# Position bias of one cross attention moved to VectorE, and two chained layer norms computed as one

## The diff under test

Two independent edits. In the biased cross attention the identity matmul that put the bias of heads 0 to 7 into the first score bank is gone, and VectorE adds the bias in PSUM for both banks, as it did for the second. The score matmuls now start their bank themselves. In layer 3 the second pass of statistics and normalisation (norm 9) is gone: norm 8 reads x and writes straight to the tile that is transposed, and GpSimd uses variance * (1 + eps) + eps * eps in place of variance + eps, which is algebraically what the two norms give one after the other. The last norm takes the number 9.

```diff
-        def norm_pool(g, n):
+        def norm_pool(g, n, twice=False):
             for j in range(2):
                 half = slice(4 * j, 4 * j + 4)
                 g.wait_ge(var_ready, 2 * n + j + 1)
-                g.tensor_scalar(shifted[:, half], MV[:, half, 1], EPS, None, ALU.add).then_inc(own_pool, 1)
+                if twice:
+                    g.tensor_scalar(shifted[:, half], MV[:, half, 1], 1.0 + EPS, EPS * EPS, ALU.mult, ALU.add)\
+                        .then_inc(own_pool, 1)
+                else:
+                    g.tensor_scalar(shifted[:, half], MV[:, half, 1], EPS, None, ALU.add).then_inc(own_pool, 1)
...
                     if g > 0:
                         pe.wait_ge(a_sub, 2 * g - 1)
-                    if A.biased:
-
-                        pe.matmul(bank[S_BANK[0]][:, :], ident,
-                                  bias1[:, i, 0:8, :].rearrange("p h k -> p (h k)"), start=True, stop=False)
                     if g > 0:
                         pe.wait_ge(a_sub, 2 * g)
...
-                                            start=not A.biased or half == 1, stop=True)
+                                            start=True, stop=True)
...
                         v.wait_ge(a_s, 2 * g + half + 1)
-                        if A.biased and half == 1:
-                            o.link(v.tensor_tensor(scores, scores, bias1[:, i, 8:16, :], ALU.add))
+                        if A.biased:
+                            o.link(v.tensor_tensor(scores, scores, bias1[:, i, 8 * half:8 * half + 8, :], ALU.add))
                         v.tensor_reduce(m, scores, AX.X, ALU.max).then_inc(a_max, 1)
...
         def l3x_vector(v, o):
-            norm_vector(v, o, x_tile, h_tile, 8, meanwhile=lambda: latent_mask_vector(v, o))
-            v.wait_ge(normed, 9 * TILES)
-            norm_vector(v, o, h_tile, lambda t: h2[:, t, :], 9)
+            norm_vector(v, o, x_tile, lambda t: h2[:, t, :], 8, meanwhile=lambda: latent_mask_vector(v, o))
...
-            for n, src in ((7, h3), (9, h2)):
-                turn_tensor(pe, lambda t, s_=src: s_[:, t, :], n, banks=(0, 1) if n == 9 else (2, 3))
+            for n, src in ((7, h3), (8, h2)):
+                turn_tensor(pe, lambda t, s_=src: s_[:, t, :], n, banks=(0, 1) if n == 8 else (2, 3))
...
-            norm_vector(v, o, x_tile, h_tile, 10)
+            norm_vector(v, o, x_tile, h_tile, 9)
...
-                    norm_pool(g, 8)
-                    norm_pool(g, 9)
+                    norm_pool(g, 8, twice=True)
```

More of the change, by code:

```diff
@@ L1667, in l3f_tensor @@
         def l3f_tensor(pe):
-            turn_tensor(pe, h_tile, 10)
+            turn_tensor(pe, h_tile, 9)
             for r in range(2 * CHUNKS):
@@ L1766, in _ @@
                 elif k == 6:
-                    norm_pool(g, 8)
-                    norm_pool(g, 9)
+                    norm_pool(g, 8, twice=True)
                     l3x_pool(g)
                 elif k == 7:
-                    norm_pool(g, 10)
+                    norm_pool(g, 9)
                 end_layer(g, k)
```

## The computation

```python
# layer 1, cross attention: 16 heads of 8 features, 64 queries and 64 keys per batch
scores = einsum('bhqd,bhkd->bhqk', Q, K) / sqrt(8)
dist = query_pos[:, :, None] - key_pos[:, None, :]
scores = scores - slopes[None, :, None, None] * dist[:, None, :, :]
m = max(scores, axis=-1)
e = exp(scores - m)
attn = e / (1.0 + sum(e, axis=-1))
...
# layer 3, cross attention: x goes in already layer-normed, and is normed again
def _layernorm(x, eps=1e-05):
    return (x - mean(x)) / sqrt(var(x) + eps)
latents = _layernorm(x)
ln = layernorm(latents, ln_l_g, ln_l_b)      # the same formula, then * g + b
q = ln @ W_q
kv = concatenate([xn @ W_kv, ln @ W_kv], axis=1)
```

## Baseline

| what | value |
|---|---|
| time, median of 3 runs | 556.59 us (555.97 to 557.12) |
| profiled execution: its own time / its span | 557.34 us / 555.5 us |
| TensorE matmul (PE), busy | 427.2 us (77% of the span) |
| TensorE weight load (PEld) | 285.6 us (51%) |
| VectorE (DVE) | 351.0 us (63%) |
| ScalarE (ACT) | 208.4 us (38%) |
| GpSimd (POOL) | 186.6 us (34%) |
| mean granted TensorE clock | 0.883 of full speed |
| biased cross attention, 112 to 150 us: PE / DVE busy of 38 us | 36.66 / 30.25 us, granted clock 1.00 |

### Its profile

How to read it: one execution, slowest core, us unless ns; L and a number is a source line. 1 busy time by engine, 2 the same in 40 slices (tenths; PEclk the granted TensorE clock), 3 DMA queues, 4 the chain that set the end, 5 groups by cost and what they waited for, 6 DMA issues and landing times. The chain is left out here.

```text
span 555.5 us, 10972 instructions
## 1 busy us (share of the span) xinstructions
PE 427.2 (77%) x4300; PEld 285.6 (51%) x4302; DVE 351.0 (63%) x1050; ACT 208.4 (38%) x467; POOL 186.6 (34%) x186
## 2 busy tenths in 40 slices
PE   4556876999859868988986778598479989558866
PEld 1523754455526446666665664255334477346525
DVE  5556884277742358777778646488646754499362
ACT  0174660254303456454453220365022313255231
POOL 3200663333011378667774433920200011310010
PEclk9876798699967999999998889899778999688869
DMA  8600000000000000000000000000100000000001
GB/s 337 289 0 1 1 2 0 2 1 2 3 1 0 0 2 3 1 3 2 2 2 2 2 2 1 0 4 2 38 2 0 0 2 0 2 0 1 0 1 38
DMA packets 5062, 10.43 MB, mean 19 GB/s; under 512 B 530, under 2 KB 3730, under 8 KB 4628
## 3 DMA queue, kind: packets, MB, share of 16 engines
q1 hardware_dynamic: 5012, 9.74, 4.6%
HBM read 9.21 MB, written 0.52 MB: 18 GB/s over the span
## 5 line engine op out<-in xcount | busy, mean ns | idle before, releaser
L209 POOL TENSOR_SCALAR var_eps<-mean_var 128x4 f32<-128x4 f32 x22 | 5.4, 245 | 193.8 <-DVE mean_var L194 193.8
L928 POOL TENSOR_TENSOR scratch<-scratch,probs 128x512 f32<-128x512 f32 x32 | 40.3, 1269 | 24.0 <-ACT scratch L917 24.0
L897 PE MATMUL bank<-HT,pack 128*128 128x256 f32 x128 | 37.7, 401 | 3.3 <-ACT scratch L917 2.8
L767 DVE TENSOR_REDUCE rowmax<-bank 128x8 f32<-128x512 f32 x32 | 22.0, 687 | 25.2 <-PE bank L640 24.8
L218 PE MATMUL bank<-pack,H 128*128 128x128 f32 x56 | 16.0, 435 | 28.2 <-DVE H L202 27.9
L225 ACT COPY HT<-bank 128x512 f32<-128x512 f32 x14 | 8.1, 586 | 76.9 <-PE bank L218 76.8
L983 DVE TENSOR_REDUCE rowmax<-bank 128x8 f32<-128x512 f32 x32 | 21.9, 685 | 20.5 <-PE bank L1081 20.5
L1005 DVE TENSOR_TENSOR probsT<-bank,probs 128x512 f32<-128x512 f32 x32 | 20.5, 682 | 19.2 <-PE bank L1118 19.2
L744 ACT ACTIVATE probs<-probs 128x512 f32<-128x512 f32 x32 | 20.3, 634 | 26.5 <-DVE probs L771 26.5
L218 PEld LDWEIGHTS bank<-pack,H 128*128 128x128 f32 x56 | 9.8, 177 | 35.9 <-issue 26.6
L1202 POOL TENSOR_TENSOR QT<-probsT 128x256 f32<-128x256 f32 x32 | 22.6, 728 | 12.5 <-DVE probsT L1005 12.5
(11 more groups left out here) (323 smaller groups left out, 1113.3 us busy)
## 6 DMA issues: line engine op xcount, KB each, us to landing
pack<-in_pack SPq DMA_DIRECT2D x1, 2048.0 KB, 10.6
pack<-in_pack SPq DMA_DIRECT2D x1, 1736.0 KB, 15.1
pack<-in_pack SPq DMA_DIRECT2D x1, 1163.5 KB, 17.4
pack<-in_pack SPq DMA_DIRECT2D x1, 576.5 KB, 5.2
X<-in_x SPq DMA_DIRECT2D x1, 512.0 KB, 4.3
ctxT<-in_ctxt SPq DMA_DIRECT2D x1, 512.0 KB
pack<-in_pack SPq DMA_DIRECT2D x1, 512.0 KB, 11.4
QT<-in_ctx SPq DMA_DIRECT2D x1, 512.0 KB
```

Source lines behind the costliest of these rows:

```text
L767: v.tensor_reduce(m, scores, AX.X, ALU.max).then_inc(a_max, 1)
L897: ins = pe.matmul(out[:, 0:2 * P], W("e_k" if kind == "K" else "e_q", P * i, P), HT[:, 2 * P * q:2 * P * q + 2 * P], start=True, stop=True)
L928: g.tensor_tensor(qx[:, q % 2, i].rearrange("p b (s k) -> p b s k", s=2), qs[q_count(n) % 2].rearrange("p (b k) -> p b k", b=4)[:, :, None ...
```

## Forecast, written ahead of the run

The prediction took layer 3 as bound by the path through two norms, the biased attention by TensorE in middle tiles and the dependent chain at the ends. 556.6 - 6.1, attention worth nothing, gave 550.5 us, between 548.7 and 552.6.

## Timing with the edit

New time over old: 0.9894, so faster.

The changed kernel takes 550.68 us (median of 4 runs, 549.83 to 552.50) against 556.76 us of the kernel before beside it. The ratio is 0.9894 with a 95% interval of 0.9874 to 0.9915, which is 4.7 to 7.0 us less. The profiled execution took 551.25 us, with a span of 549.5 us.

What follows compares the result with a forecast made beforehand.

Steps and rivals of the forecast that it cites:

- A norm lies whole on the path: Start of layer 3: with one norm, the write of the tile TensorE waits for begins 6.1 us earlier.
- The limit of the middle tiles passes from TensorE to VectorE: Biased attention, middle: TensorE falls to 5.1 us, VectorE rises to 5.7; four full tiles gain about 0.4 us each, 1.6 us.
- In filling and draining VectorE's chain sets the pace: Biased attention, three filling and draining intervals: the added 0.69 us lies on the scores-maximum-subtraction chain, about 2.1 us lost.
- The first tile gains 1.3 us net: Biased attention, start: a 2.05 us bias matmul at the low clock gives way to a 0.69 us addition.
- Longer waits leave TensorE at the low clock for about a tile: Biased attention, early: longer waits may keep TensorE at the low clock a tile more, about 0.8 us back.
- The sum forecast for the attention: Biased attention: gains and losses make -0.8 us, the low clock gives about 0.8 back, so worth nothing.
- The strongest way to the other side: Biased attention: waits hold TensorE at 1.2 GHz, 5.1 us becomes about 10, kernel near 580 us; slower had chance 0.04.

## Looking back

### Why the prediction was right

The main cause of the measured 6 us (550.68 against 556.76 us, 4.7 to 7.0 us less) is the layer norm that is gone from the start of the layer 3 attention. With the single norm alone the kernel took 549.4 and 550.4 us in two jobs; with the bias move alone it took 557.0 us, no difference (ratio 1.0008, 0.9982 to 1.0034). That interval leaves room for a cost of the bias move of up to about 2 us.

- **A norm lies whole on the path, 6.1 us.** Right. From the residual addition to the first write of the tile for TensorE the trace has 10.55 us before and 4.40 after, 6.15 us. Up to the reciprocal further on, 5.85 us of it were left. A third norm put in cost 7.0 us (5.8 to 8.1), 5.94 of them in that stretch. GpSimd waits for VectorE's statistics, VectorE for GpSimd's power operation (the 1/sqrt), and TensorE stood idle 5.07 us in the kernel before until it could transpose the result.
- **The limit of the middle tiles passes from TensorE to VectorE, 6.13 to 5.7 us, 1.6 us over four tiles.** Right: 5.64 us. In the profiled execution three intervals between the scores of two tiles gave 0.57, 0.49 and 0.49 us, 1.55 us; in a second execution a fourth gave 0.36. Putting the identity matmul back beside VectorE's additions brought 6.12 us again; leaving the bias of these heads out altogether gave 5.27 us.
- **In filling and draining VectorE's chain sets the pace, and the added 0.7 us lies on it in three places, 2.1 us.** Right: from the scores of the second tile to those of the third it was 4.66 us and became 5.48, from the seventh to the eighth 4.89 and became 5.63, and from the last scores to the end of the attention 13.4 and became 14.2, which makes 2.4 us. With the bias of the second, third and last tile left to TensorE the first of these was 4.67 us again, and the attention took 57.26 instead of 59.34 us.
- **The first tile gains 1.3 us net.** Right: the first score matmul came 4.78 instead of 6.76 us after the first projection, 1.98 us, and the added operation behind it takes 0.7.
- **Longer waits leave TensorE at the low clock for about a tile, 0.8 us.** Right in size once, by luck. In the profiled execution the scores of the third tile took 1.98 instead of 1.09 us, behind a wait of 2.34 us, and the interval was 0.9 us longer than in a second execution of the same kernel, where it did not happen; nor did it in the profiled execution of the bias move alone. The sum forecast for the attention was 0 (-0.8 before the clock); it measured -0.2 us in the first, -0.7 in the second and -0.4 with the bias move alone.
- **The strongest way to the other side, the clock held at 1.2 GHz through the attention, near 580 us.** It did not come: the granted clock from 115 to 150 us was 0.97 of 2.4 GHz (1.00 before), and seven of the eight tiles' score matmuls in the profile were wholly or partly at the full clock (1.09 us in six, 1.56 in one).

What the prediction did not have is how much unchanged code moves. Between the attention and layer 3, where no line differs, the profiled executions took from 308.1 to 313.1 us, and the part of layer 3 behind the reciprocal from 28.9 to 30.9 us with the same code. In the profiled execution after, unchanged code cost 0.6 us ahead of the attention and 0.9 behind it, and gave 1.4 back behind the reciprocal. Agreement within 0.2 us of the forecast is therefore better than the method can promise; the terms were right to about half a microsecond, and that the rest cancelled was luck. It is not even sure that the middle moves by chance alone: it took 309.3 to 310.2 us in five profiled executions of kernels in which the identity matmul runs for every tile, and 310.2 to 313.1 in five of kernels in which VectorE adds every bias instead. A small cost of the bias move behind the attention would look like that, and no run separates it.

### What to carry to other kernels

Before moving work between two engines, price each stretch of the pipeline by its own limit: the middle by the busier engine, the ends by the dependent chain; here 1.02 us taken from TensorE for 0.69 us on VectorE was worth nothing over eight tiles, and splitting by tile (the chain's engine relieved at the ends, the busy one in the middle) was worth 2 us in the stage. Look for two chained normalisations that fold into one, since the statistics, the power and the application each wait for the one before: here that was 6.1 us. A saving of 1 us in a stage with a half idle TensorE has to be measured at the end of the kernel, and over several executions: what the clock gives or takes a few steps later was here as large.

### What the runs showed of the hardware

The two fills of 64x1024 on GpSimd, 0.95 and 0.98 us, stretched four normalisations of 128x128 on VectorE from 1.12 to 2.15 us when they ran at the same time. Moved ahead into a wait of GpSimd they stretched none, though the time of the kernel did not change (551.56 us with them moved, 550.68 and 551.32 us without).

The clock was less predictable than expected. The same 16 score matmuls took 1.10 us in one execution and 1.70 us in another of the same kernel, and 1.98 us in variants that differ only in some stage earlier. Two neighbouring stretches of layer 3 traded time in these two executions: 23.46 us up to the reciprocal and 29.46 behind it, then 22.77 and 30.43. With the fills moved they took 21.84 and 30.89 us. With four matmuls without use in TensorE's wait as well, the scores took 1.09 us and the second stretch 29.22 us; in a kernel where TensorE then waited 3.14 us before the scores, they took up to 1.98 us in spite of these matmuls. The Trainium skill, page "TensorE: Matmul & The Clock Gate", section "What's actually happening", says that the slow state is the default, that activity of the array lifts it, and that the moment of the switch is not tied to the start of the kernel; the two durations in one kernel agree with that. That the 308.1 to 313.1 us of the unchanged code between the biased attention and layer 3 have this cause alone is not shown: the granted clock there was 0.91 in four executions of 308.1 to 309.4 us and 0.88 to 0.89 in the others, but one of those took only 309.1 us.
